# Words in place of bf16 parts: GpSimd's shift, correction and bias in a 16-head attention on Trainium2

## Chip, core and metric

One core of a Trainium2 chip runs the whole kernel. The metric is the device time of one execution in microseconds. Engines: TensorE (PE, weight loads PEld), VectorE (DVE), ScalarE (ACT), GpSimd (POOL), SyncE (SP), which issues most DMAs.

## What is computed

Input x is 16 x 1024 x 256. Causal attention with 16 heads of 16 dimensions, where every head's scores get a bias from the head before:

```python
for i in range(H):                       # 16 heads, one after the other
    q_rot = _apply_rotary(q[:, i], cos, sin)
    k_rot = _apply_rotary(k[:, i], cos, sin)
    att = jnp.einsum('btd,bsd->bts', q_rot, k_rot) * scale
    if cascade_bias is not None:
        att = att + cascade_w[i - 1] * cascade_bias
    att = jnp.where(causal, -jnp.inf, att)
    att = jax.nn.softmax(att, axis=-1)
    head_outputs.append(jnp.einsum('bts,bsd->btd', att, v[:, i]))
    cascade_bias = jnp.mean(att, axis=1, keepdims=True)
```

Then a projection, a residual and a layer norm, an expert layer (8 experts, each token goes to one) and a second residual and layer norm.

## The kernel before

The attention works in turns. A unit u is one pair of batch row and head (256 of them, four batch rows side by side), and a tile of 128 tokens is a block, eight per unit. Each unit is done twice. In turn u the scores are made with queries on the partitions: TensorE fills a bank with one piece (`fill_a`, L1250), VectorE adds the causal window and takes the row maximum (L1576, twelve pieces), ScalarE takes exp and the row sum (`exp_a`, L1445). Two turns later the scores are made again with keys on the partitions (`fill_b`, L1263 and the mask L1265), ScalarE takes exp (`exp_b`, L1455) with column sums, and TensorE multiplies by v (L1281). The second pass has no place for a per-row number in ScalarE's instruction, so what is subtracted from each row, the maximum and the logarithm of the sum, enters as extra rows of the stacked queries: `q_stack` and `k_stack` hold bf16 parts whose products add up to fp32 precision.

GpSimd makes these rows between the two passes, on tiles of 128 x 8 (one column per block):

- `guess_of` (L1937): an approximate logarithm of the row sum from its bits. ScalarE then takes egl = exp(-guess) (L1468).
- `parts_of` (L1944 to L1950): shift = neg_max - guess, split into three bf16 parts; each part is written in bf16 beside the fp32 value, so most steps come in pairs.
- `lack_of` (L1955 to L1971): ratio = row_sum * egl, the missing logarithm as a polynomial of d = ratio - 1 with terms up to d to the fourth, split in two parts.
- `bias_of` (L1925 to L1931), 240 times: column sums of the unit before in the same row, times the cascade weight, split into three parts.

All parts lie in `bits` (128 x 64, bf16). TensorE transposes it (`rows`, L1302, `bits` is the stationary operand), VectorE copies the result to `rowsT` (`rows_copy`, L1590), and SyncE sends it with two transfers to `q_stack` (shift, L2131) and `k_stack` (bias, L2135). The shift of unit u must be there for `fill_b(u, 0)`, the bias for `fill_a` of the unit four further on.

The order of every engine's work is written ahead by a planner, `timetable` (L357). It simulates the five engines with a cost for every kind of work: `ATTENTION` (L408) for the small kinds, `SIDE` (L334) for the rest, with due times counted back from ScalarE's fixed order (`due`, L590). Side work (projections and rotation of q and k, output projection, routing, experts) is placed between the attention's steps where the costs say that it fits. A changed cost can thus move any instruction of any queue, and the banks of the scores. Each engine takes its own list in order; semaphores alone hold it back. On GpSimd the list also has the rotation's steps (`qk_cross`, `qk_sin`, `qk_first`, `qk_third`, 1.2 to 1.5 us each) and the indirect DMAs (L2034, L2040, 1.0 us each). `small` counts up a semaphore after each small operation, and `pool.wait_ge(s_small, ev)` holds a dependent one until the count is reached.

Of the kernel before, what the change touches and what calls it, by code (L numbers as in the profile page):

```python
# [5 lines left out]
BF16 = mybir.dt.bfloat16  # L6
I32 = mybir.dt.int32
ALU = mybir.AluOpType
# [6 lines left out]
P = 128  # L15
# [23 lines left out]
def block_kernel(nc, x, xt, wqkv, wproj, wproj_t, cascade, gate, experts, ident_d, identb_d, mask_d, window_d, prefix_d,  # L39
# [7 lines left out]
    TB = T // P  # L47
# [8 lines left out]
    NPART = 3  # L56
# [6 lines left out]
    TURNED = (NPART + NSHIFT) * TB  # L63
# [10 lines left out]
    ROW = C + 1  # L74
    EPS = 1e-5
    LN2 = 0.6931471805599453
    WB = 512
    STRIP = 32
    TURN_AT = 3
# [277 lines left out]
    def timetable():  # L357
# [28 lines left out]
        def work(kind, key):  # L386
# [16 lines left out]
            if kind == "exp_b":  # L403
# [1 line left out]
                return busy, busy + 0.1  # L405
            return ATTENTION[kind]

        ATTENTION = dict(egl=(0.1, 0.2), biased=(1.28, 1.38), guess=(0.28, 0.3), parts=(1.05, 1.1), lack=(2.37, 2.4), rows=(0.18, 0.25), rows_copy=(0.16, 0.22),  # L408
                         o_move=(0.34, 0.42))

        def goes_on(w):
# [552 lines left out]
    with ctx:  # L964
        def sb(name, shape, dt=F32):
            return ctx.enter_context(nc.sbuf_tensor(name, shape, dt))
# [12 lines left out]
        identb = sb("identb", [P, P], BF16)  # L979
# [11 lines left out]
        w_cas = sb("w_cas", [P, NH - 1])  # L991
# [14 lines left out]
        parts = proj(NPARTS * NPART * WB // 2).bitcast(BF16).rearrange("p (a n c) -> p a n c", a=NPARTS, n=NPART)  # L1006
# [30 lines left out]
        lack = sb("lack", [P, TB])  # L1037
        shiftv = sb("shiftv", [P, TB])
        biasv = sb("biasv", [P, TB])
        rest = sb("rest", [P, 2, TB])  # L1040
        bits = sb("bits", [P, TURNED], BF16)
        rowsT = sb("rowsT", [TURNED, 2, P], BF16)
        o_sb = sb("o_sb", [P, 2, SLOTS, 2 * P])
        g_room = sb("g_room", [P, 2 * P])
# [132 lines left out]
        s_set_up = signal("s_set_up")  # L1177
# [5 lines left out]
        s_shifted, s_biased = signal("s_shifted"), signal("s_biased")  # L1183
        s_small = signal("s_small")
# [5 lines left out]
        s_rows, s_rows_out = signal("s_rows"), signal("s_rows_out")  # L1190
# [35 lines left out]
        def piece_room(bank, c):  # L1226

            return bank_ap(bank)[:, 0:PIECES[c][2] - PIECES[c][1]]

        def where(p):  # L1230

            base = (2 if p % 2 == 0 else 4) * WB
            return base, base + B_LONG[p]

        def tensor_program(engine):
# [50 lines left out]
            for stage in orders["PE"]:  # L1286
                    kind, n = stage.kind, stage.key
                    room = bank_ap(stage.bank) if stage.bank is not None else None
# [8 lines left out]
                    elif kind == "rows":  # L1297
# [228 lines left out]
        def vector_program(engine):  # L1526
# [34 lines left out]
            for stack in (q_stack, k_stack):  # L1561
                rows = stack[ROWS_QK:ROWS_B, :, :, :].rearrange("r a b t -> r (a b t)").bitcast(F32)
# [30 lines left out]
            for stage in orders["DVE"]:  # L1593
                    kind, n = stage.kind, stage.key
                    room = bank_ap(stage.bank) if stage.bank is not None else None
# [7 lines left out]
                    elif kind == "o_move":  # L1603
                        _, h, slot = coords(n)
# [88 lines left out]
                    elif kind == "f_logit":  # L1693
# [134 lines left out]
                    elif kind == "r_ids":  # L1828
                        dve.wait_ge(s["r_take"], nth["r_take", n])
                        if n >= 2:  # L1830
                            for r in range(RUN[n - 2]):
                                for q in range(BATCH):
# [9 lines left out]
                        ev = chained(engine.tensor_scalar(number[:, 1, :], number[:, 0, :], 0.0, float(2 * NTOK), ALU.is_equal,  # L1842
                                                          ALU.mult))
# [58 lines left out]
        def pool_program(engine):  # L1902
            pool = Line(engine)
            own = [0]

            def small(made):

                made.then_inc(s_small, 1)
                own[0] += 1
                return own[0]  # L1910

            def part(first, i):
                return bits[:, first + i * TB:first + (i + 1) * TB]

            shift_at, bias_at = NPART * TB, 0

            def bias_of(x_):

                w = x_ - 3
                h, left = coords(w)[1], rest[:, 1, :]  # L1920
# [3 lines left out]
                sums, weight = col_sum[:, w % 2, :], w_cas[:, h:h + 1]  # L1924
                small(engine.tensor_scalar(biasv[:, :], sums, weight, None, ALU.mult))  # L1925
                ev = small(engine.tensor_scalar(part(bias_at, 0), sums, weight, None, ALU.mult))
                pool.wait_ge(s_small, ev)
                small(engine.tensor_tensor(left, biasv[:, :], part(bias_at, 0), ALU.subtract))
                ev = small(engine.tensor_tensor(part(bias_at, 1), biasv[:, :], part(bias_at, 0), ALU.subtract))
                pool.wait_ge(s_small, ev)  # L1930
                engine.tensor_tensor(part(bias_at, 2), left, part(bias_at, 1), ALU.subtract).then_inc(s_biased, 1)  # L1931

            def guess_of(x_):
                u = x_ - 1
# [3 lines left out]
                                     0.0298 - 127 * LN2, ALU.mult, ALU.add).then_inc(s_guess, 1)  # L1938

            def parts_of(x_):  # L1940
                n, left = (x_ - 1) % 2, rest[:, 0, :]
                pool.wait_ge(s_rows, x_ - 1)
                pool.wait_ge(s_guess, x_)
                small(engine.tensor_tensor(shiftv[:, :], neg_max[:, n, :], guess[:, :], ALU.subtract))  # L1944
                ev = small(engine.tensor_tensor(part(shift_at, 0), neg_max[:, n, :], guess[:, :], ALU.subtract))
                pool.wait_ge(s_small, ev)
                small(engine.tensor_tensor(left, shiftv[:, :], part(shift_at, 0), ALU.subtract))
                ev = small(engine.tensor_tensor(part(shift_at, 1), shiftv[:, :], part(shift_at, 0), ALU.subtract))
                pool.wait_ge(s_small, ev)
                small(engine.tensor_tensor(part(shift_at, 2), left, part(shift_at, 1), ALU.subtract))  # L1950

            def lack_of(x_):
                n = (x_ - 1) % 2
# [5 lines left out]
                pool.wait_ge(s_small, ev_p)  # L1959
                ev_p = small(engine.tensor_tensor(poly[:, 1, :], poly[:, 0, :], poly[:, 0, :], ALU.mult))  # L1960
                pool.wait_ge(s_small, ev_d)
                small(engine.tensor_tensor(square[:, :], d_[:, :], d_[:, :], ALU.mult))
                pool.wait_ge(s_small, ev_p)
                ev = small(engine.tensor_scalar(poly[:, 0, :], poly[:, 1, :], 1 / 4, 7 / 18, ALU.mult, ALU.add))
                pool.wait_ge(s_small, ev)
                ev = small(engine.tensor_tensor(square[:, :], square[:, :], poly[:, 0, :], ALU.mult))
                pool.wait_ge(s_small, ev)
                small(engine.tensor_tensor(lack[:, :], square[:, :], d_[:, :], ALU.subtract))
                ev = small(engine.tensor_tensor(part(shift_at, NPART), square[:, :], d_[:, :], ALU.subtract))
                pool.wait_ge(s_small, ev)  # L1970
                engine.tensor_tensor(part(shift_at, NPART + 1), lack[:, :], part(shift_at, NPART),  # L1971
                                     ALU.subtract).then_inc(s_shifted, 1)

            crossed_at = {}
# [309 lines left out]
```

## Time and profile before

| | |
|---|---|
| median of 3 runs | 3284.02 us (3282.36 to 3284.48) |
| span of the profiled execution | 3342.7 us, 95190 instructions (the page gives no time around it) |
| busy: PE, DVE, ACT, POOL | 2958.7 (89%), 2740.2 (82%), 3049.1 (91%), 2145.9 (64%) us |
| attention at full rate | 84 to about 3090 us |
| granted clock of TensorE | 0.970 on average (2.4 GHz is 1.0) |

The profiled execution is 58.7 us longer than the median of the others. A row of waits reads: engine and line, what it waited for, the sum in us, how many times, the longest. A row of the timeline reads: start and duration in us, engine, line, operation, out<-in, and in brackets the idle time just before with what ended it. Times of the trace count from the span's start.

### The profile page before, as it was taken

What the parts mean: (1) busy time and instruction counts of PE and PEld (TensorE: products, weight loads), DVE (VectorE), ACT (ScalarE), POOL (GpSimd) and SP (SyncE); (2) the same over time, 40 slices, a digit from 0 to 9 for tenths busy, and PEclk for the clock granted to TensorE, in tenths of its full rate; (3) what the DMA queues carried; (4) which work ended last, traced back from release to release, by engine and by line L of the source; (5) the groups of instructions that cost most, each with busy time, mean ns of one, the idle gap of its engine ahead of it and who ended that gap; (6) DMA issues with size and microseconds to landing.
All of it is one profiled execution on the core that took longest, in us unless ns stands there. A gap on an engine that the chain in (4) does not pass through costs nothing. (4 is left out here: it accounts for less than half of the span.)

```text
span 3342.7 us, 95190 instructions
## 1 busy us (share of the span) xinstructions
PE 2958.7 (89%) x29668; PEld 1651.9 (49%) x29668; DVE 2740.2 (82%) x9904; ACT 3049.1 (91%) x8909; POOL 2145.9 (64%) x6194
## 2 busy tenths in 40 slices
PE   7899988998999889999999988999999998888765
PEld 3444444444455445555555544555555554555554
DVE  8677778877898888788899887888888988888844
ACT  4899999999999999999999998999999999999534
POOL 6577676776565577677566567667756654666356
PEclk8899999999999999999999999999999999999977
DMA  5333333332444333443454433344444332345454
GB/s 174 119 87 119 95 99 122 91 112 87 122 118 115 113 103 117 123 127 113 121 167 124 124 91 115 106 140 131 123 139 131 112 95 62 113 120 157 140 177 148
DMA packets 278427, 400.49 MB, mean 120 GB/s; under 512 B 62117, under 2 KB 177837, under 8 KB 277920
## 3 DMA queue, kind: packets, MB, share of 16 engines
q1 hardware_dynamic: 262672, 356.01, 35.9%
q0 software_dynamic: 14976, 37.34, 3.8%
q8 instruction: 236, 3.87, 0.5%
q14 instruction: 271, 2.22, 0.2%
q10 hardware_dynamic: 272, 1.05, 0.1%
HBM read 289.38 MB, written 104.40 MB: 118 GB/s over the span
## 5 line engine op out<-in xcount | busy, mean ns | idle before, releaser
L1445 ACT ACTIVATE att_a<-att_a,neg_max 128x128 f32<-128x128 f32 (+7 forms) x2048 | 1673.1, 817 | 32.8 <-DVE neg_max L1576 31.4
L1455 ACT ACTIVATE att_t<-scores 128x1024 f32<-128x1024 f32 (+7 forms) x2048 | 1400.6, 684 | 63.0 <-PE scores L1265 45.9
L1263 PE MATMUL scores<-q_stack,k_stack 104*128 104x512 bf16 (+3 forms) x3072 | 843.8, 333 | 129.1 <-ACT att_t L1455 107.9
L1281 PE MATMUL pv<-att_t,v_sb 128*32 128x256 f32 (+7 forms) x16384 | 725.9, 295 | 14.2 <-DVE o_sb L1607 8.8
L1576 DVE CUSTOM_DVE_ANT_0 att_a<-scores,window 128x512 f32<-128x512 f32 (+3 forms) x1020 | 593.0, 591 | 155.8 <-ACT att_a L1445 64.3
L1576 DVE CUSTOM_DVE_ANT_0 att_a<-side,window 128x512 f32<-128x512 f32 (+3 forms) x1028 | 586.9, 580 | 145.6 <-ACT att_a L1445 73.0
L1281 PEld LDWEIGHTS pv<-att_t,v_sb 128*32 128x32 f32 x16384 | 430.3, 110 | 357.1 <-issue 195.3
L1263 PEld LDWEIGHTS scores<-q_stack,k_stack 104*128 104x128 bf16 x3072 | 264.7, 98 | 508.1 <-ACT att_t L1455 304.4
L1250 PE MATMUL side<-k_stack,q_stack 99*128 99x512 bf16 (+3 forms) x1541 | 478.1, 333 | 38.9 <-DVE neg_max L1576 17.4
L1250 PE MATMUL scores<-k_stack,q_stack 99*128 99x512 bf16 (+3 forms) x1531 | 481.5, 336 | 32.9 <-DVE neg_max L1576 21.2
L1455 ACT ACTIVATION_READ_ACCUMULATOR att_t<-scores 128x1 f32 x2048 | 499.7, 244 | 0.0
L1445 ACT ACTIVATION_READ_ACCUMULATOR att_a<-att_a,neg_max 128x1 f32 x2048 | 496.1, 242 | 0.0
L1265 PE MATMUL scores<-identb,mask 128*128 128x128 bf16 x2048 | 451.5, 222 | 0.0
L1576 DVE CUSTOM_DVE_ANT_0 att_a<-scores,window,neg_max 128x512 f32<-128x512 f32 (+3 forms) x511 | 280.6, 549 | 19.7 <-remote 10.6
L1991 POOL TENSOR_TENSOR of_proj<-of_proj 128x512 f32<-128x512 f32 x120 | 163.4, 1361 | 207.4 <-DVE of_proj L1617 206.8
L1925 POOL TENSOR_SCALAR biasv<-col_sum,w_cas 128x8 f32<-128x8 f32 x240 | 86.5, 360 | 324.9 <-ACT att_t L1455 309.0
L1576 DVE CUSTOM_DVE_ANT_0 att_a<-side,window,neg_max 128x512 f32<-128x512 f32 (+3 forms) x513 | 278.8, 543 | 12.1 <-remote 7.8
L1576 DVE DVE_READ_ACCUMULATOR2_ANT neg_max<- 128x1 f32 x3072 | 252.8, 82 | 0.0
L1265 PEld LDWEIGHTS scores<-identb,mask 128*128 128x128 bf16 x2048 | 201.7, 98 | 88.3 <-issue 16.1
L1250 PEld LDWEIGHTS side<-k_stack,q_stack 99*128 99x128 bf16 x1541 | 143.1, 98 | 185.3 <-DVE neg_max L1576 60.3
L1250 PEld LDWEIGHTS scores<-k_stack,q_stack 99*128 99x128 bf16 x1531 | 142.1, 98 | 177.1 <-DVE neg_max L1576 63.9
L2040 POOL DMA_INDIRECT out<-runner_r,out_id x137 | 142.6, 1041 | 97.4 <-DVE runner_r L1898 43.4
(346 smaller groups left out, 5105.3 us busy)
## 6 DMA issues: line engine op xcount, KB each, us to landing
runner_r<-in_experts SPq DMA_DIRECT2D x137, 384.0 KB
of_proj<-in_xt SPq DMA_DIRECT2D x49, 1024.0 KB
qk_parts<-of_proj SPq DMA_DIRECT2D x128, 384.0 KB
q_stack<-qk_parts SPq DMA_DIRECT2D x256, 96.0 KB
k_stack<-qk_parts SPq DMA_DIRECT2D x256, 96.0 KB
q_stack<-qk_parts SPq DMA_DIRECT2D x256, 64.0 KB
k_stack<-qk_parts SPq DMA_DIRECT2D x256, 64.0 KB
head_out<-o_sb SPq DMA_DIRECT2D x252, 64.0 KB
```

What stands on the lines that cost most here:

```text
L1250: engine.matmul(piece_room(stage.bank, c), qs[0:ROWS_A, i * P:(i + 1) * P], ks[0:ROWS_A, low:high], start=True, stop=True).then_inc(s_a_fi ...
L1263: engine.matmul(scores[:, c0:c1], ks[0:ROWS_B, j * P:(j + 1) * P], qs[0:ROWS_B, j * P + c0 - base:j * P + c1 - base], start=True, stop=True)
L1265: engine.matmul(scores[:, base:base + P], mask[:, :], identb[:, :], start=False, stop=True, skip_group_check=True).then_inc(s_b_filled, 1)
L1281: made = engine.matmul(pv[32 * c:32 * c + 32, 0:2 * P].rearrange("p (n r) -> p n r", r=STRIP)[:, j:TB, :], lhsT, w[:, 0:TB - j, c * STRIP: ...
L1445: engine.activation(taken, taken, EXP, scale=-1.0, bias=neg_max[:, n, i:i + 1], accum_out=row_sum[:, n, i:i + 1]).then_inc(s_exp_a, 1)
L1455: engine.activation(att_t[:, ring:ring + end - base], scores[:, base:end], EXP, accum_out=col_sum[:, n, j:j + 1]).then_inc(s_exp_b, 1)
L1576: engine.tensor_tensor_reduce(out=att_a[:, ring + low:ring + high], in0=piece_room(stage.bank, c), in1=window[:, T - A_LONG[p] + low:T - A ...
L1925: small(engine.tensor_scalar(biasv[:, :], sums, weight, None, ALU.mult))
L1991: crossed_at[n] = small(engine.tensor_tensor(crossed, crossed, sine[:, cols], ALU.mult))
L2040: engine.indirect_dma_start(out=out.rearrange("b t c -> (b t) c"), out_offset=bass.IndirectOffsetOnAxis(ap=out_id[:, n[0] % 2, j:j + 1], a ...
```

## The change

`bits` (bf16) becomes `words` (fp32, same 128 x 64). A value is written once, in fp32, and its upper 16 bits, read as bf16 (`upper`), are the part: cut off and no longer rounded. TensorE's transposition reads the upper halves, which lie 4 bytes apart. The next part is the word minus its own upper half, again in one operation. Bias goes from five to three instructions, parts from five to three, and the correction from ten to seven, since its polynomial now ends with the third power and has a constant fitted for it. Three costs of the planner are changed.

```diff
+    GUESSED = 0.03
+    HALF_UP = 0.5 + 0.207 * GUESSED ** 2
...
-        ATTENTION = dict(egl=(0.1, 0.2), biased=(1.28, 1.38), guess=(0.28, 0.3), parts=(1.05, 1.1), lack=(2.37, 2.4), ...
+        ATTENTION = dict(egl=(0.1, 0.2), biased=(0.95, 1.0), guess=(0.28, 0.3), parts=(0.8, 0.85), lack=(2.0, 2.05), ...
...
-        bits = sb("bits", [P, TURNED], BF16)
+        words = sb("words", [P, TURNED])
...
+        def upper(first, n):
+            return words[:, first:first + n].bitcast(BF16)[:, 1::2]
...
-                        engine.transpose(room[0:TURNED, 0:P // 2].bitcast(BF16), bits[:, :], identb[:, :]).then_inc(s_rows, 1)
+                        engine.transpose(room[0:TURNED, 0:P // 2].bitcast(BF16), upper(0, TURNED), identb[:, :]).then_inc(s_rows, 1)
...
-            engine.memset(bits[:, :], 0.0).then_inc(s_set_up, 1)
+            engine.memset(words[:, :], 0.0).then_inc(s_set_up, 1)
...
-                small(engine.tensor_scalar(biasv[:, :], sums, weight, None, ALU.mult))
-                ev = small(engine.tensor_scalar(part(bias_at, 0), sums, weight, None, ALU.mult))
+                ev = small(engine.tensor_scalar(word(bias_at, 0), col_sum[:, w % 2, :], w_cas[:, h:h + 1], None, ALU.mult))
                 pool.wait_ge(s_small, ev)
-                small(engine.tensor_tensor(left, biasv[:, :], part(bias_at, 0), ALU.subtract))
-                ev = small(engine.tensor_tensor(part(bias_at, 1), biasv[:, :], part(bias_at, 0), ALU.subtract))
+                ev = small(engine.tensor_tensor(word(bias_at, 1), word(bias_at, 0), taken(bias_at, 0), ALU.subtract))
                 pool.wait_ge(s_small, ev)
-                engine.tensor_tensor(part(bias_at, 2), left, part(bias_at, 1), ALU.subtract).then_inc(s_biased, 1)
+                engine.tensor_tensor(word(bias_at, 2), word(bias_at, 1), taken(bias_at, 1), ALU.subtract).then_inc(s_biased, 1)
...
-                small(engine.tensor_tensor(shiftv[:, :], neg_max[:, n, :], guess[:, :], ALU.subtract))
-                ev = small(engine.tensor_tensor(part(shift_at, 0), neg_max[:, n, :], guess[:, :], ALU.subtract))
+                ev = small(engine.tensor_tensor(word(shift_at, 0), neg_max[:, n, :], guess[:, :], ALU.subtract))
                 pool.wait_ge(s_small, ev)
-                small(engine.tensor_tensor(left, shiftv[:, :], part(shift_at, 0), ALU.subtract))
-                ev = small(engine.tensor_tensor(part(shift_at, 1), shiftv[:, :], part(shift_at, 0), ALU.subtract))
+                ev = small(engine.tensor_tensor(word(shift_at, 1), word(shift_at, 0), taken(shift_at, 0), ALU.subtract))
                 pool.wait_ge(s_small, ev)
-                small(engine.tensor_tensor(part(shift_at, 2), left, part(shift_at, 1), ALU.subtract))
+                small(engine.tensor_tensor(word(shift_at, 2), word(shift_at, 1), taken(shift_at, 1), ALU.subtract))
...
-                ev_p = small(engine.tensor_scalar(poly[:, 0, :], ratio[:, :], -5 / 3, None, ALU.add))
-                ev_d = small(engine.tensor_scalar(d_[:, :], ratio[:, :], -1.0, None, ALU.add))
...
+                ev = small(engine.tensor_scalar(d_[:, :], ratio[:, :], -1.0, None, ALU.add))
                 pool.wait_ge(s_small, ev)
+                small(engine.tensor_scalar(poly[:, 0, :], d_[:, :], -1 / 3, HALF_UP, ALU.mult, ALU.add))
+                ev = small(engine.tensor_tensor(square[:, :], d_[:, :], d_[:, :], ALU.mult))
                 pool.wait_ge(s_small, ev)
+                ev = small(engine.tensor_tensor(poly[:, 1, :], square[:, :], poly[:, 0, :], ALU.mult))
                 pool.wait_ge(s_small, ev)
+                ev = small(engine.tensor_tensor(word(shift_at, NPART), poly[:, 1, :], d_[:, :], ALU.subtract))
+                pool.wait_ge(s_small, ev)
+                engine.tensor_tensor(word(shift_at, NPART + 1), word(shift_at, NPART), taken(shift_at, NPART),
                                      ALU.subtract).then_inc(s_shifted, 1)
```

## Rows read from the trace of the kernel before

**Rows 1.** Busy time by stretch: start:end, length, busy and count per engine, clock, DMA share, GB/s
```profile
84.00:3090.00 3006.00, 2734.81 (x28292) 1495.33 (x28291) 2521.45 (x9121) 2899.43 (x8538) 1964.82 (x5984) 0.98 0.39 115
...
3090.00:3343.00 253.00, 164.00 (x1159) 124.58 (x1147) 148.86 (x647) 112.10 (x300) 128.41 (x154) 0.84 0.50 154
```

**Rows 2.** Waits of ScalarE, 84 to 3090 us: sum in us, times, longest
```profile
ACT att_t L1455 <- PE scores L1265: 40.0, 50, 3.6
ACT att_a L1445 <- DVE neg_max L1576: 27.2, 35, 4.4
ACT egl L1468 <- POOL guess L1937: 15.5, 28, 1.7
```

**Rows 3.** Timeline of GpSimd, one turn: start us, duration us, instruction
```profile
1515.89 0.32 POOL L1925 TENSOR_SCALAR biasv<-col_sum,w_cas 128x8 f32<-128x8 f32 x1 [5.09 <-ACT att_t L1455]
1516.20 0.38 POOL L1926 TENSOR_SCALAR bits<-col_sum,w_cas 128x8 bf16<-128x8 f32 x1
1516.67 0.20 POOL L1928 TENSOR_TENSOR rest<-biasv,bits 128x8 f32<-128x8 f32 x1
...
1517.40 0.20 POOL L1937 TENSOR_SCALAR guess<-row_sum 128x8 f32<-128x8 int32 x1
1517.68 0.20 POOL L1944 TENSOR_TENSOR shiftv<-neg_max,guess 128x8 f32<-128x8 f32 x1
1517.84 0.20 POOL L1945 TENSOR_TENSOR bits<-neg_max,guess 128x8 bf16<-128x8 f32 x1
1518.12 0.20 POOL L1947 TENSOR_TENSOR rest<-shiftv,bits 128x8 f32<-128x8 f32 x1
...
1518.71 0.20 POOL L1955 TENSOR_TENSOR ratio<-row_sum,egl 128x8 f32<-128x8 f32 x1
1519.01 0.24 POOL L1957 TENSOR_SCALAR poly<-ratio 128x8 f32<-128x8 f32 x1
1519.33 0.23 POOL L1958 TENSOR_SCALAR d_<-ratio 128x8 f32<-128x8 f32 x1
1519.53 0.20 POOL L1960 TENSOR_TENSOR poly<-poly 128x8 f32<-128x8 f32 x1
...
1520.86 0.20 POOL L1971 TENSOR_TENSOR bits<-lack,bits 128x8 bf16<-128x8 f32 x1
```

**Rows 4.** Timeline of ScalarE, the same turn
```profile
1517.78 0.23 ACT L1468 ACTIVATE egl<-guess 128x8 f32<-128x8 f32 x1
```

**Rows 5.** Waits of TensorE's weight loads, 84 to 3090 us
```profile
PEld side L1302 <- POOL bits L1971: 30.0, 68, 1.6
PEld scores L1302 <- POOL bits L1971: 26.8, 63, 1.4
PEld scores L1263 <- DMA q_stack<-rowsT: 21.9, 29, 1.4
...
PEld scores L1250 <- DMA k_stack<-rowsT: 12.3, 27, 0.9
PEld side L1250 <- DMA k_stack<-rowsT: 10.6, 18, 1.6
```

**Rows 6.** Waits of SyncE's DMA queue, 84 to 3090 us
```profile
SPq L2131 <- DVE rowsT L1590: 767.1, 186, 10.9
```

**Rows 7.** Timeline of GpSimd, the last turn
```profile
3104.55 0.20 POOL L1971 TENSOR_TENSOR bits<-lack,bits 128x8 bf16<-128x8 f32 x1
```

**Rows 8.** Timeline of ScalarE, the last turn
```profile
3110.36 1.02 ACT L1455 ACTIVATE att_t<-scores 128x1024 f32<-128x1024 f32 x1 [1.17 <-PE scores L1265]
```

**Rows 9.** Instructions on the tile bits, 300 to 3000 us: durations in ns, min/median/max
```profile
L1947 POOL TENSOR_TENSOR rest<-shiftv,bits x228: 201/201/734, 306.9 to 2990.5; 128x8 f32<-128x8 f32 x114
...
L1302 PEld LDWEIGHTS side<-identb,bits x123: 106/106/106, 333.5 to 2983.0; 128*64 128x64 bf16 x123
```

**Rows 10.** Instructions of line 1415, weight loads: ns, min/median/max
```profile
L1415 PEld LDWEIGHTS side<-runner_r x584: 186/192/338, 1266.6 to 3297.5; 128*128 128x128 f32 x195
```

**Rows 11.** Instructions of line 1870, 300 to 3000 us: ns, min/median/max
```profile
L1870 DVE TENSOR_SCALAR runner_r<-runner_r x98: 326/348/2499, 1256.1 to 2997.0; 128x256 f32<-128x256 f32 x98
```

More of the change, by code:

```diff
@@ L406, in work @@
             return ATTENTION[kind]
-        ATTENTION = dict(egl=(0.1, 0.2), biased=(1.28, 1.38), guess=(0.28, 0.3), parts=(1.05, 1.1), lack=(2.37, 2.4), rows=(0.18, 0.25), rows_copy=(0.16, 0.22),
+        ATTENTION = dict(egl=(0.1, 0.2), biased=(0.95, 1.0), guess=(0.28, 0.3), parts=(0.8, 0.85), lack=(2.0, 2.05), rows=(0.18, 0.25), rows_copy=(0.16, 0.22),
                          o_move=(0.34, 0.42))
@@ L1036, in block_kernel @@
         poly = sb("poly", [P, 2, TB])
[L1037 to L1040, printed above, removed]
-        bits = sb("bits", [P, TURNED], BF16)
+        words = sb("words", [P, TURNED])
         rowsT = sb("rowsT", [TURNED, 2, P], BF16)
@@ L1910, in small, with word, taken @@
                 return own[0]
-            def part(first, i):
-                return bits[:, first + i * TB:first + (i + 1) * TB]
+            def word(first, i):
+                return words[:, first + i * TB:first + (i + 1) * TB]
+            def taken(first, i):
+                return upper(first + i * TB, TB)
             shift_at, bias_at = NPART * TB, 0
@@ L1919, in bias_of @@
                 w = x_ - 3
-                h, left = coords(w)[1], rest[:, 1, :]
+                h = coords(w)[1]
                 pool.wait_ge(s_rows, x_ - 1)
@@ L1923, in bias_of @@
                 pool.wait_ge(s_set_up, CASCADE)
-                sums, weight = col_sum[:, w % 2, :], w_cas[:, h:h + 1]
-                small(engine.tensor_scalar(biasv[:, :], sums, weight, None, ALU.mult))
-                ev = small(engine.tensor_scalar(part(bias_at, 0), sums, weight, None, ALU.mult))
+                ev = small(engine.tensor_scalar(word(bias_at, 0), col_sum[:, w % 2, :], w_cas[:, h:h + 1], None, ALU.mult))
                 pool.wait_ge(s_small, ev)
-                small(engine.tensor_tensor(left, biasv[:, :], part(bias_at, 0), ALU.subtract))
-                ev = small(engine.tensor_tensor(part(bias_at, 1), biasv[:, :], part(bias_at, 0), ALU.subtract))
+                ev = small(engine.tensor_tensor(word(bias_at, 1), word(bias_at, 0), taken(bias_at, 0), ALU.subtract))
                 pool.wait_ge(s_small, ev)
-                engine.tensor_tensor(part(bias_at, 2), left, part(bias_at, 1), ALU.subtract).then_inc(s_biased, 1)
+                engine.tensor_tensor(word(bias_at, 2), word(bias_at, 1), taken(bias_at, 1), ALU.subtract).then_inc(s_biased, 1)
             def guess_of(x_):
@@ L1940, in parts_of @@
             def parts_of(x_):
-                n, left = (x_ - 1) % 2, rest[:, 0, :]
+                n = (x_ - 1) % 2
                 pool.wait_ge(s_rows, x_ - 1)
                 pool.wait_ge(s_guess, x_)
-                small(engine.tensor_tensor(shiftv[:, :], neg_max[:, n, :], guess[:, :], ALU.subtract))
-                ev = small(engine.tensor_tensor(part(shift_at, 0), neg_max[:, n, :], guess[:, :], ALU.subtract))
+                ev = small(engine.tensor_tensor(word(shift_at, 0), neg_max[:, n, :], guess[:, :], ALU.subtract))
                 pool.wait_ge(s_small, ev)
-                small(engine.tensor_tensor(left, shiftv[:, :], part(shift_at, 0), ALU.subtract))
-                ev = small(engine.tensor_tensor(part(shift_at, 1), shiftv[:, :], part(shift_at, 0), ALU.subtract))
+                ev = small(engine.tensor_tensor(word(shift_at, 1), word(shift_at, 0), taken(shift_at, 0), ALU.subtract))
                 pool.wait_ge(s_small, ev)
-                small(engine.tensor_tensor(part(shift_at, 2), left, part(shift_at, 1), ALU.subtract))
+                small(engine.tensor_tensor(word(shift_at, 2), word(shift_at, 1), taken(shift_at, 1), ALU.subtract))
             def lack_of(x_):
@@ L1956, in lack_of @@
                 pool.wait_ge(s_small, ev)
-                ev_p = small(engine.tensor_scalar(poly[:, 0, :], ratio[:, :], -5 / 3, None, ALU.add))
-                ev_d = small(engine.tensor_scalar(d_[:, :], ratio[:, :], -1.0, None, ALU.add))
[L1959 to L1964, printed above, removed]
+                ev = small(engine.tensor_scalar(d_[:, :], ratio[:, :], -1.0, None, ALU.add))
                 pool.wait_ge(s_small, ev)
-                ev = small(engine.tensor_tensor(square[:, :], square[:, :], poly[:, 0, :], ALU.mult))
+                small(engine.tensor_scalar(poly[:, 0, :], d_[:, :], -1 / 3, HALF_UP, ALU.mult, ALU.add))
+                ev = small(engine.tensor_tensor(square[:, :], d_[:, :], d_[:, :], ALU.mult))
                 pool.wait_ge(s_small, ev)
-                small(engine.tensor_tensor(lack[:, :], square[:, :], d_[:, :], ALU.subtract))
-                ev = small(engine.tensor_tensor(part(shift_at, NPART), square[:, :], d_[:, :], ALU.subtract))
+                ev = small(engine.tensor_tensor(poly[:, 1, :], square[:, :], poly[:, 0, :], ALU.mult))
                 pool.wait_ge(s_small, ev)
-                engine.tensor_tensor(part(shift_at, NPART + 1), lack[:, :], part(shift_at, NPART),
+                ev = small(engine.tensor_tensor(word(shift_at, NPART), poly[:, 1, :], d_[:, :], ALU.subtract))
+                pool.wait_ge(s_small, ev)
+                engine.tensor_tensor(word(shift_at, NPART + 1), word(shift_at, NPART), taken(shift_at, NPART),
                                      ALU.subtract).then_inc(s_shifted, 1)
```

## The prediction

> **What bounds the kernel now.** I began with the busy times of three stretches [rows 1]. From 84 to 3090 us, the attention, ScalarE works 2899.4 of 3006 us (96%), TensorE 91%, VectorE 84%, GpSimd 65%. So ScalarE, with its sixteen exponentials per turn (one turn for each of the 256 pairs of batch row and head), bounds this stretch. After 3090 us its share falls to 44%; there the last projections and experts run, and the edited lines matter only in the first few us. A faster GpSimd can then win only what ScalarE waits: 3006 - 2899.4 = 106.6 us, 3.2% of the span, is the roof of any gain there.
>
> Second view, ScalarE's own waits in that stretch [rows 2]: 40.0 us for scores of TensorE, 27.2 us for row maxima of VectorE, and 15.5 us, in 28 waits of 0.55 us, for GpSimd's guess (L1468 needs L1937). Only the last names GpSimd; it could stand behind the others.
>
> Third view, one turn of GpSimd in order of time [rows 3]. Bias, guess, parts and correction are one chain of small instructions of 0.2 to 0.3 us on 8 columns. A pair with no wait between starts 0.16 us apart (L1944, L1945), a dependent one 0.28 us (L1945 to L1947). The turn takes 1515.89 to 1521.06 us. ScalarE's egl, which the correction needs, stands ready at 1518.01 [rows 4], 0.70 us ahead of L1955 at 1518.71.
>
> Fourth, who waits at the far end. The words go through TensorE's transposition (L1302), VectorE's copy and SyncE's two transfers to the stacks. TensorE's weight loads wait 56.8 us for L1971 and then 21.9 + 12.3 + 10.6 = 44.8 us, in 74 waits of 0.61 us on average, for rowsT to land [rows 5]. SyncE's queue stands 767.1 us, 186 times, on VectorE's copy of these rows [rows 6], with the next heads' stack loads queued behind it. It is mostly ahead of its work, so this is not time lost as it stands.
>
> **The change part by part.**
> Bias, 240 times: five instructions become three. Now L1925 to the start of the guess takes 1517.40 - 1515.89 = 1.51 us. After: one tensor_scalar (0.32 us and the 0.09 us until a dependent one starts), then two dependent steps of 0.28: 0.97 us. About -0.5.
> Parts, 256 times: five become three. Now L1944 to L1955 is 1.03 us; two pair steps (0.16 and 0.15) go: 0.72 us. -0.3.
> Correction, 256 times: ten become seven. Now 1518.71 to 1521.06, 2.35 us. After: product 0.30, d_ 0.32, linear factor 0.20, square 0.28, product 0.28, word 0.28, last word 0.20: 1.86 us. -0.5.
> Together -1.3 us of GpSimd per turn, 256 x 1.3 = some 330 us of its time, a little less of it busy. It costs and gives nothing by itself: GpSimd is idle for a third, and ScalarE's exponentials cover it. What counts is when the words are complete. In the turn shown the shorter bias and parts would bring L1955 to 1517.9, before egl's end at 1518.01, which then holds it: 0.15 us is lost there, and the words are earlier by 1.15. I take 1.1 us for most turns.
>
> First gain, the guess: bias runs ahead of the guess, so its 0.5 us is nearly the mean wait of 0.55. But some of the 28 waits are behind a long GpSimd operation and not behind the bias. I take half of 15.5: -8 us (ends 0 and -15).
> Second gain, the landings: 1.1 us is more than nearly each of the 74 waits, so some 40 us of TensorE's waiting goes. TensorE has 9% idle and its queue is in order, so most is absorbed; ScalarE's 40.0 + 27.2 us behind TensorE and VectorE have many other causes. I take a quarter of 44.8, some -10 us (ends 0 and -45, where all of it reached ScalarE). SyncE's queue is freed 1.1 us earlier per turn too; the stack loads behind it are covered by being ahead, and I give them nothing.
> Third, the last turn, where no other work covers the chain: the last word is complete at 3104.75 [rows 7], and ScalarE waits 1.17 us of TensorE until 3110.36 for the first scores that need it [rows 8]: -1 us.
>
> Costs. The transposition's weights become 16-bit values 4 bytes apart. No row has such a load: from below, the present one, 106 ns [rows 9]; nothing under that, since no column is saved. From above, the 32-bit load of 128 columns, 192 ns [rows 10]: +0.09 us x 256 = 22 us of TensorE's queue, of which a quarter would be 5 us on the end. I take 0 to the sum, since the present load has the same 64 columns, and keep +5 for the range. The Trainium skill (SBUF — State Buffer, on the 16-byte cachelines under Door 1) lets bf16 reads be strided up to 8 elements for free, here 2; by it the upper end would fall away. GpSimd reads the same halves as its second operand; its bf16 operand now (L1947) takes 0.20 us like the fp32 one (L1944), so 0, with the same reservation. The one memset on the wider tile, once before the attention, is hidden behind the first loads.
>
> A long operation of VectorE on SBUF, L1870, is 348 ns in the median and 2499 ns at most [rows 11], while GpSimd's small ones stretch to 734 (L1947) [rows 9]. The Trainium skill (GPSIMD Engine Reference, section 8, Key points) says that GpSimd's SBUF interfaces are shared with VectorE and contended by its two-port or two-input instructions. By that rule seven GpSimd instructions fewer per turn would take a few us off VectorE too, and the sum would be a little larger; I leave it out.
>
> The planner. The function timetable writes every engine's order from costs, and three of these costs change (1.28 to 0.95, 1.05 to 0.8, 2.37 to 2.0). All orders are therefore made anew, side jobs and banks included. The new costs stand to my 0.97, 0.72 and 1.86 as well as the old stood to 1.51, 1.03 and 2.35, so no order gets much worse informed. I put 0, with +-8 us for chance.
>
> Sum: -8 - 10 - 1 = -19 us on the profiled execution of 3342.7 us (its page gives its span and no time around it). That is 58.7 us above the median of the unprofiled runs, 3284.0; in their scale 19 x 3284/3343 is still 19, less a little for absorbed stalls: 3266 us, -0.55%. About 0.2%, 6.6 us, is what a measurement of this kernel can tell from no change.
>
> **The rivals.**
> Hidden (0.20). Words that come earlier only lengthen TensorE's and SyncE's slack, and each of ScalarE's waits is replaced by its neighbour, a row maximum that is late for another reason. For it: ScalarE's own rows name GpSimd for 15.5 us only. Against it: TensorE's 74 waits for landings. Time: 3284 +- 6.
> Reordered for the worse (0.12). The planner now sets L1302 earlier in TensorE's queue by the full 1.2 us that it saves, while on the chip egl or a long GpSimd operation holds the words back. TensorE stands at L1302, with score and pv products behind it. It waits 56.8 us now; if every turn adds 0.4 us, 100 us are added, a quarter reaches ScalarE, +25, less half of the gains: 3284 + 25 - 10 = 3299. It decides once the waits for L1971 double. For it: 131 such waits already. Against: the planner's new costs are above my estimates for parts and correction.
> All of it (0.12). The landings' 45 us and the guess's 15 reach ScalarE nearly fully, since a late turn delays the next one too: 3284 - 40 = 3244.
>
> **How the numbers follow.** My forecast, a gain of 8 to 30 us, has 0.56. Faster by over 0.2%: 0.56 + 0.12 = 0.68; within: 0.20; slower: 0.12. The range reaches from the full gain, 3244, to just above no change with the load's +5: 3287.
>
> **What would show it.** GpSimd busy some 320 us below its 1964.8, roughly 1650 us in the attention stretch. Right: ScalarE's wait for the guess under 8 us, TensorE's waits for rowsT under 15 us, ScalarE's idle time lower by some 19 us. Wrong: rowsT waits gone and ScalarE's idle time at 106 (hidden), or TensorE's waits for the last word over 100 us (reordered). A weight load at L1302 far from 106 ns would refute the cost of the stride.

## The result, and the profile after

The changed kernel takes 3261.78 us in the median (3259.49 to 3265.61), before 3283.91 us: ratio 0.9929, 95% interval 0.9917 to 0.9941. It is 22.1 us faster.

The profile of before that stands ahead of the prediction is of an unusually long execution (3342.7 us where the runs take 3284). The kernel before was therefore timed and profiled once more (ratio 0.9997, 0.9988 to 1.0006), and what follows is compared with that execution, of 3277.7 us, which I call before, again.

> The kernel before, unchanged, timed and profiled once more. All theories: 3284 us. It is there for its profile: the one shown ahead of the prediction spans 3342.7 us, 59 more than the median, and if this one spans some 3282 us, ScalarE's idle time between 84 us and the end of the attention should be lower than the 106.6 us shown, some 70 us; the comparison of waits with the changed kernel then goes by this profile.

Page of the changed kernel:

```profile
span 3258.5 us, 93407 instructions
...
PE 2933.3 (90%) x29668; PEld 1635.9 (50%) x29668; DVE 2696.4 (83%) x9899; ACT 3037.6 (93%) x8916; POOL 1808.7 (56%) x4434
```

Busy time of the stretch from 84 to 3000 us of before, again, columns as in [rows 1]:

```profile
84.00:3000.00 2916.00, 2668.18 (x27819) 1456.22 (x27819) 2478.73 (x8943) 2844.93 (x8393) 1923.28 (x5878) 0.99 0.39 116
```

The same stretch of the changed kernel:

```profile
84.00:3000.00 2916.00, 2693.80 (x28101) 1468.95 (x28101) 2462.04 (x9041) 2868.68 (x8487) 1617.16 (x4214) 0.99 0.41 118
```

GpSimd is 306 us less busy, and in the same 2916 us ScalarE does 23.8 us more work: its idle time falls from 71.1 to 47.3 us, as much as the whole gain. Whom it waited for shows where that came from. Before, again, against [rows 2]:

```profile
ACT att_a L1445 <- DVE neg_max L1576: 27.6, 37, 4.2
ACT att_t L1455 <- PE scores L1265: 25.9, 36, 3.6
ACT egl L1468 <- POOL guess L1937: 14.1, 24, 1.6
```

and the changed kernel (84 to 3000 us, sum, times, longest):

```profile
ACT att_t L1456 <- PE scores L1266: 24.6, 30, 4.2
ACT att_a L1446 <- DVE neg_max L1577: 17.3, 29, 2.6
...
ACT egl L1469 <- POOL guess L1938: 2.1, 5, 0.6
```

The guess gave 12.0 us, the row maxima 10.3, the scores 1.3. One turn of GpSimd in the changed kernel, beside [rows 3]:

```profile
1504.75 0.31 POOL L1928 TENSOR_SCALAR words<-col_sum,w_cas 128x8 f32<-128x8 f32 x1 [0.56 <-ACT att_t L1456]
1505.14 0.20 POOL L1930 TENSOR_TENSOR words<-words 128x8 f32<-128x8 f32 x1
1505.42 0.20 POOL L1932 TENSOR_TENSOR words<-words 128x8 f32<-128x8 f32 x1
1505.70 0.20 POOL L1938 TENSOR_SCALAR guess<-row_sum 128x8 f32<-128x8 int32 x1
1505.98 1.27 POOL L1992 TENSOR_TENSOR of_proj<-of_proj 128x512 f32<-128x512 f32 x1
1507.20 0.20 POOL L1945 TENSOR_TENSOR words<-neg_max,guess 128x8 f32<-128x8 f32 x1
...
1507.92 0.20 POOL L1954 TENSOR_TENSOR ratio<-row_sum,egl 128x8 f32<-128x8 f32 x1
1508.21 0.24 POOL L1956 TENSOR_SCALAR d_<-ratio 128x8 f32<-128x8 f32 x1
1508.53 0.20 POOL L1958 TENSOR_SCALAR poly<-d_ 128x8 f32<-128x8 f32 x1
1508.80 0.20 POOL L1959 TENSOR_TENSOR square<-d_ 128x8 f32<-128x8 f32 x1
...
1509.64 0.20 POOL L1965 TENSOR_TENSOR words<-words 128x8 f32<-128x8 f32 x1
```

Bias to guess takes 0.95 us, parts 0.72, correction 1.92. But here the planner puts a rotation step of 1.27 us (L1992) between guess and parts: a piece of what was saved is spent on side work at once. Side work stands at this place in 118 of the 256 turns, in the order of before in 82.

At the far end, waits of TensorE's weight loads from 84 to 3000 us, of before, again:

```profile
PEld side L1302 <- POOL bits L1971: 29.5, 69, 1.6
PEld scores L1302 <- POOL bits L1971: 28.0, 67, 1.1
PEld scores L1263 <- DMA q_stack<-rowsT: 20.3, 32, 0.9
PEld side L1250 <- DMA k_stack<-rowsT: 13.9, 24, 1.6
PEld scores L1250 <- DMA k_stack<-rowsT: 13.7, 30, 1.2
```

The same view of the changed kernel:

```profile
PEld side L1303 <- POOL words L1965: 24.1, 46, 0.9
PEld scores L1303 <- POOL words L1965: 23.9, 44, 1.3
PEld side L1251 <- DMA k_stack<-rowsT: 22.7, 33, 1.7
...
PEld scores L1251 <- DMA k_stack<-rowsT: 10.5, 20, 1.7
PEld scores L1264 <- DMA q_stack<-rowsT: 9.0, 14, 1.7
```

The waits for landings are nearly what they were, 47.9 and 42.2 us. The words come earlier, yet TensorE waits for the transfers nearly as long.

### The profile page after: what moved, and what is told of

Its sections match the earlier page's. It is cut to its first block, busy times and chain, and to the rows that moved or that the text cites. A ratio compares the mean times of both kernels' runs of the same rounds, so it can differ in the third digit from the quotient of the medians.

```text
span 3258.5 us, 93407 instructions
## 1 busy us (share of the span) xinstructions
PE 2933.3 (90%) x29668; PEld 1635.9 (50%) x29668; DVE 2696.4 (83%) x9899; ACT 3037.6 (93%) x8916; POOL 1808.7 (56%) x4434
## 4 chain that ended last, share of the span: by engine, by line
PE 35%; ACT 29%; DVE 13%; issue 12%; DMA 4%; SPq 4%; POOL 4%; ACTq 0%; DVEq 0%; POOLq 0%
ACT att_a L1446 14%; ACT att_t L1456 13%; PE scores L1264 9%; PE pv L1282 6%; DVE att_a L1577 6%; PE scores L1251 3%; PE side L1251 3%; PE side L1314 2%; SPq L2074 2%; PE scores L1314 2%; PE scores L1266 2%; DMA k_stack<-rowsT 1%; PE scores L1416 1%; PE side L1341 1%; PE scores L1341 1%
## 5 line engine op out<-in xcount | busy, mean ns | idle before, releaser
L1446 ACT ACTIVATE att_a<-att_a,neg_max 128x128 f32<-128x128 f32 (+7 forms) x2048 | 1747.7, 854 | 22.3 <-DVE neg_max L1577 21.7
L1456 ACT ACTIVATE att_t<-scores 128x1024 f32<-128x1024 f32 (+7 forms) x2048 | 1480.8, 723 | 28.9 <-PE scores L1266 28.2
L1577 DVE CUSTOM_DVE_ANT_0 att_a<-scores,window 128x512 f32<-128x512 f32 (+3 forms) x1053 | 609.5, 590 | 161.4 <-ACT att_a L1446 92.7
L1577 DVE CUSTOM_DVE_ANT_0 att_a<-side,window 128x512 f32<-128x512 f32 (+3 forms) x995 | 569.0, 582 | 142.1 <-ACT att_a L1446 81.9
L1456 ACT ACTIVATION_READ_ACCUMULATOR att_t<-scores 128x1 f32 x2048 | 580.9, 284 | 0.0
L1446 ACT ACTIVATION_READ_ACCUMULATOR att_a<-att_a,neg_max 128x1 f32 x2048 | 572.4, 279 | 0.0
L1264 PEld LDWEIGHTS scores<-q_stack,k_stack 104*128 104x128 bf16 x3072 | 257.0, 98 | 513.8 <-ACT att_t L1456 332.9
L1251 PE MATMUL scores<-k_stack,q_stack 99*128 99x512 bf16 (+3 forms) x1575 | 489.2, 332 | 15.7 <-DVE neg_max L1577 8.3
L1251 PE MATMUL side<-k_stack,q_stack 99*128 99x512 bf16 (+3 forms) x1497 | 468.7, 332 | 34.3 <-DMA k_stack<-rowsT 13.1
L1928 POOL TENSOR_SCALAR words<-col_sum,w_cas 128x8 f32<-128x8 f32 x240 | 78.0, 325 | 410.9 <-ACT att_t L1456 394.7
```

Of the source, the lines that this page charges most:

```text
L1251: engine.matmul(piece_room(stage.bank, c), qs[0:ROWS_A, i * P:(i + 1) * P], ks[0:ROWS_A, low:high], start=True, stop=True).then_inc(s_a_fi ...
L1264: engine.matmul(scores[:, c0:c1], ks[0:ROWS_B, j * P:(j + 1) * P], qs[0:ROWS_B, j * P + c0 - base:j * P + c1 - base], start=True, stop=True)
L1446: engine.activation(taken, taken, EXP, scale=-1.0, bias=neg_max[:, n, i:i + 1], accum_out=row_sum[:, n, i:i + 1]).then_inc(s_exp_a, 1)
L1456: engine.activation(att_t[:, ring:ring + end - base], scores[:, base:end], EXP, accum_out=col_sum[:, n, j:j + 1]).then_inc(s_exp_b, 1)
L1577: engine.tensor_tensor_reduce(out=att_a[:, ring + low:ring + high], in0=piece_room(stage.bank, c), in1=window[:, T - A_LONG[p] + low:T - A ...
L1928: ev = small(engine.tensor_scalar(word(bias_at, 0), col_sum[:, w % 2, :], w_cas[:, h:h + 1], None, ALU.mult))
```

## The experiments

Two questions: do the shorter operations or the new order of the queues give the 22 us, and if the operations, through which wait? All ratios are against the kernel before on the same chip. A difference in us from the changed kernel is one of medians of different sessions; from the ratios it comes out within 3 us of it.

### Operations or order

The planner's three new costs move 2187 of the 7466 stages in TensorE's queue, 523 of 1886 in GpSimd's. The two halves of the change can be had alone.

```diff
 # new_ops_old_costs: the changed kernel, with
-        ATTENTION = dict(egl=(0.1, 0.2), biased=(0.95, 1.0), guess=(0.28, 0.3), parts=(0.8, 0.85), lack=(2.0, 2.05), ...
+        ATTENTION = dict(egl=(0.1, 0.2), biased=(1.28, 1.38), guess=(0.28, 0.3), parts=(1.05, 1.1), lack=(2.37, 2.4), ...
```

> The changed kernel's instructions with the three planner costs of before, so every queue has the order of before. Theory (the chain is shorter, words come earlier): most of the 22 us gain stays, 3260 to 3270 us. Rival (the gain is the planner's new order): 3284 us, no change from before. The difference between the two is the order's part alone.

3264.11 us, ratio 0.993 (0.9917 to 0.9944). The short operations in the old order give the whole gain. The two orders reach it in different ways, as the last exp of the attention shows, in before, again, in new_ops_old_costs and in the changed kernel:

```profile
3075.11 0.59 ACT L1455 ACTIVATE att_t<-scores 128x512 f32<-128x512 f32 x1
...
3052.45 0.59 ACT L1456 ACTIVATE att_t<-scores 128x512 f32<-128x512 f32 x1
...
3041.16 0.59 ACT L1456 ACTIVATE att_t<-scores 128x512 f32<-128x512 f32 x1
```

With the order of before the attention ends at 3053.0 in place of 3075.7 us, and what follows it takes 203.5 us in place of 202.0. In the changed kernel it ends at 3041.7, another 11 us earlier, but the rest takes 216.8 us, since more side work is left for it (TensorE works 138.6 us there, 131.2 in new_ops_old_costs). The new order gains in one place what it loses in the other.

```diff
 # old_ops_new_costs: the kernel before, with
-        ATTENTION = dict(egl=(0.1, 0.2), biased=(1.28, 1.38), guess=(0.28, 0.3), parts=(1.05, 1.1), lack=(2.37, 2.4), ...
+        ATTENTION = dict(egl=(0.1, 0.2), biased=(0.95, 1.0), guess=(0.28, 0.3), parts=(0.8, 0.85), lack=(2.0, 2.05), ...
```

> The instructions of before in the order of the changed kernel (its three costs). Theory (shorter chain): no gain, 3284 us, or up to 15 us slower, since this order puts the transposition where the words are not yet complete. Rival (new order): 3262 us, like the changed kernel.

3364.72 us, ratio 1.0241 (1.0227 to 1.0255): 78 us slower, where both theories had expected at most 15. The new order alone is a loss, and a large one. Its waits of TensorE's weight loads, 84 to 3000 us:

```profile
PEld scores L1302 <- POOL bits L1971: 116.6, 116, 2.3
PEld side L1302 <- POOL bits L1971: 112.8, 102, 2.4
```

TensorE stands 229 us at the transposition, four times as long as before: this order has it where, on average, only the shorter chain is done.

### Latency, occupancy, and what the planner knows

Small instructions that compute nothing needed were put at two places of the changed kernel, first with the planner's costs as they are.

```diff
 # idle_after_words
                 engine.tensor_tensor(word(shift_at, NPART + 1), ...).then_inc(s_shifted, 1)
+                pool.wait_ge(s_set_up, READY)
+                pool.wait_ge(s_small, own[0])
+                for k in range(5):
+                    ev = small(engine.tensor_tensor(spare[:, k, :], minus_half[:, :], minus_half[:, :], ALU.mult))
+                    pool.wait_ge(s_small, ev)
```

> The changed kernel with five small dependent GpSimd instructions of 4 columns (about 1.4 us) behind the last word of each turn, after the signal to TensorE: GpSimd is as busy as before, while the words come as early as after the change. Theory (latency of the words): within 5 us of 3262. Rival (GpSimd was too busy; side jobs of it profit): back to some 3280 us.

3303.37 us, ratio 1.0051 (1.0037 to 1.0065), 41 us over the changed kernel. The words are not later by their own chain, so the latency theory as I had put it is wrong here, and the cost is also twice what the rival expected. In ScalarE's waits it is the guess that moved most, from 2.1 to 21.9 us: GpSimd comes late to the next things in its queue, and so the words of the next turn are late too, by 0.27 us on average (measured from the unit's last exp of the first pass).

```profile
ACT egl L1470 <- POOL guess L1939: 21.9, 38, 1.6
```

The same loop with four passes, ahead of that last instruction:

> The changed kernel with four such dependent instructions (about 1.1 us) ahead of the last word of each turn, same order of every queue as the changed kernel: the words come about as late as before. Theory (latency of the words): the gain is lost, 3275 to 3290 us, and TensorE waits for rowsT as long as before. Rival (occupancy or order): like the run with the same work behind the words.

3380.43 us, ratio 1.0283 (1.0269 to 1.0297), far above what any theory had given: 118 us more for 1.13 us a turn (289 us in all), with 258.8 us of waits at the transposition. The landings, 25.8 us, did not grow. TensorE's waits, 84 to 3000 us:

```profile
PEld scores L1304 <- POOL words L1971: 133.2, 116, 2.3
PEld side L1304 <- POOL words L1971: 125.6, 107, 2.4
```

Then both once more, with the planner told.

```diff
 # late_word_planned: idle_before_last_word, with
-lack=(2.0, 2.05)
+lack=(3.13, 3.18)
 # idle_after_planned: idle_after_words, with (busy, finished)
-lack=(2.0, 2.05)
+lack=(3.3, 2.05)
```

> The kernel with four dependent instructions (1.13 us) ahead of the last word, now with the planner's cost of the correction raised by the same 1.13 us. Theory A (what costs is a word that is later than its place in TensorE's queue): nearly all of the 118 us of the unplanned version come back, 3275 to 3290 us, since the chain is about as long as before the change. Theory B (a longer chain costs by its length, planned or not): 3350 us or more.

3272.54 us, ratio 0.996 (0.9946 to 0.9974): 108 of the 118 us come back. The last word is as late as before the change (5.41 us behind the last exp of the first pass, 5.25 before), and the kernel is still 12 us faster than before. Its last exp of the attention:

```profile
3073.85 0.59 ACT L1457 ACTIVATE att_t<-scores 128x512 f32<-128x512 f32 x1
```

The attention ends at 3074.4 us, only 1.3 earlier than before and 32.7 later than in the changed kernel. So within the attention the longer chain costs all that the change had gained there, planned or not; the whole kernel loses less because this order leaves less for the end (198.6 us behind the attention, 216.8 in the changed kernel). Where the rest of the 12 us comes from is open.

> The kernel with five instructions (1.30 us) behind the last word, with the planner told that GpSimd is busy for so much longer while the words come at the same time. Theory A (a GpSimd that is behind its plan delays the bias, the guess and the side jobs): from 3303 back to 3262 to 3270 us. Theory B (GpSimd's time itself is scarce): stays near 3300 us.

3267.54 us, ratio 0.9951 (0.9937 to 0.9965): 36 of the 41 us come back. GpSimd is nearly as busy as before the change (1864.6 us from 84 to 3000, before, again, 1923.3), and the gain is mostly there. The attention even ends a little earlier than in the changed kernel, at 3038.1 us, with 226.4 us behind it:

```profile
3037.51 0.59 ACT L1457 ACTIVATE att_t<-scores 128x512 f32<-128x512 f32 x1
```

In the attention GpSimd's time is not scarce; what costs is a last word that comes late, and above all falling behind the plan. In the whole kernel a length that the planner knows costs 11 and 6 us over the changed kernel, and the same length unannounced 118 and 41 us. Each is one order of the queues, so a few us of it can be that order's own.

### Which part, in the order of before

All the following have exactly the queues of before. Old operations write their bf16 results into the upper halves of the wide tile.

```diff
 # short_bias_only: parts_of and lack_of as before, each result by
-                    part(first, i)
+                    taken(first, i)
 # short_rest_only: bias_of as before in the same manner, parts_of and lack_of as changed
```

> In the order and with the costs of before: only the bias is shortened (five to three instructions), parts and correction have the old instructions, written as bf16 into the upper halves of the same wide tile. 0.46 of the 1.21 us go. If the three parts count alike by length: 22.7 x 0.46 / 1.21 = 9 us, 3277 us. If the guess's waits behind the bias carry the gain: 15 us or more, 3270 us. If only the last word's time carries it, the same 9 us or less.

3264.97 us, ratio 0.9944 (0.9931 to 0.9958). The shorter bias alone gives 18 us. ScalarE's wait for the guess is 4.2 us. That looked like the guess.

> The complement of the run with the short bias: order and costs of before, the bias with its five old instructions, parts and correction shortened (0.75 of the 1.21 us). Theory G (the gain comes with the guess, which stands behind the bias): little gain, 3279 to 3284 us, and ScalarE still waits some 14 us for the guess. Theory L (length of the chain up to the last word): 0.75 / 1.21 of 22 us, 3270 us. If it too reaches 3265, either shortening is enough alone and GpSimd only has to catch up somewhere in the turn.

3266.76 us, ratio 0.995 (0.9936 to 0.9963): 16 us without the bias. Theory G, little gain, falls. What happened is close to the last sentence of what was expected: either shortening is nearly enough alone.

Two runs with the short bias and two small dependent instructions more (0.56 us), on one side of the guess and on the other:

```diff
 # idle_before_guess: at the end of bias_of; idle_after_guess: in parts_of, after its wait for s_guess
+                pool.wait_ge(s_set_up, READY)
+                pool.wait_ge(s_small, own[0])
+                for k in range(2):
+                    ev = small(engine.tensor_tensor(spare[:, k, :], minus_half[:, :], minus_half[:, :], ALU.mult))
+                    pool.wait_ge(s_small, ev)
```

> The short bias alone, order of before, with two small dependent instructions (0.56 us) behind the bias's signal and ahead of the guess: bias words early, guess and last word as late as before or 0.1 us later. Theory G: the gain of 20 us is gone, 3283 to 3290 us. Theory B (the bias's own words or its signal carry it): 3265 us.

3283.95 us, ratio 1.0005 (0.9996 to 1.0014): the gain is gone.

> The short bias alone, order of before, with the same two instructions ahead of the parts, behind the guess: the guess stays early, the last word is as late as before. Theory G: the gain stays, 3265 to 3270 us, and ScalarE's wait for the guess stays at some 4 us. Theory L: 3283 us or more, like the run with the idle ahead of the guess.

3281.68 us, ratio 0.9997 (0.9988 to 1.0006): gone as well, though the guess stays earlier (wait 8.6 us against 15.1). So an earlier guess is not enough. The run does not tell what the guess is worth by itself, since the last word is 0.20 us later in it than in the kernel before (5.45 against 5.25). All with the order of before, from the waits of 84 to 3000 us (the last word: `side` and `scores` added):

| kernel | waits for the last word | for the guess | for landings | attention ends | ratio |
|---|---|---|---|---|---|
| before, again | 57.5 | 14.1 | 47.9 | 3075.7 | 0.9997 |
| idle ahead of the guess | 62.0 | 15.1 | 50.7 | 3080.7 | 1.0005 |
| idle behind the guess | 88.8 | 8.6 | 53.0 | 3075.8 | 0.9997 |
| short bias only | 19.0 | 4.2 | 44.3 | 3056.5 | 0.9944 |
| short rest only | 4.4 | 9.0 | 40.7 | 3063.6 | 0.9950 |
| all short (new_ops_old_costs) | 1.8 | 3.1 | 43.4 | 3053.0 | 0.9930 |

TensorE's waits for the last word, with the idle instructions behind the guess, and with the short bias only:

```profile
PEld side L1308 <- POOL words L1982: 45.8, 86, 1.6
PEld scores L1308 <- POOL words L1982: 43.0, 81, 1.9
...
PEld scores L1307 <- POOL words L1976: 9.7, 23, 1.2
PEld side L1307 <- POOL words L1976: 9.3, 24, 1.1
```

The rows behind its last line, waits of TensorE's weight loads in new_ops_old_costs:

```profile
PEld scores L1264 <- DMA q_stack<-rowsT: 23.1, 32, 1.2
PEld side L1251 <- DMA k_stack<-rowsT: 10.8, 24, 0.9
PEld scores L1251 <- DMA k_stack<-rowsT: 9.5, 26, 0.9
...
PEld side L1303 <- POOL words L1965: 1.0, 2, 0.7
PEld scores L1303 <- POOL words L1965: 0.8, 1, 0.8
```

In this order the gain goes with two waits together, TensorE's for the last word and ScalarE's for the guess, and it saturates: once TensorE mostly finds the words ready, a further 0.75 us of shortening (from short bias only to all short) gives 0.14%, which the intervals do not tell from nothing. The column of landings hardly moves. Why, a mean over the 256 turns shows, each measured from the end of the unit's last exp of the first pass: from before, again, to all short, the last word is complete at 5.25 and then 4.15 us, 1.10 earlier, but the transposition starts at 5.63 and then 5.47, only 0.16 earlier. It has its place in TensorE's queue behind score and pv products, and copy and transfers follow it. In the order of the changed kernel the last word is complete at 4.44 and the transposition starts at 5.03. There TensorE still waits 48.0 us for the last word, with the same gain: in that order the transposition itself stands earlier, and the size of this wait says little by itself.

### Meant as a shorter chain still

```diff
 # interleaved_steps: the changed kernel, with parts_of ending after word 0, and lack_of beginning
+                pool.wait_ge(s_small, first_at[x_])
+                second = small(engine.tensor_tensor(word(shift_at, 1), word(shift_at, 0), taken(shift_at, 0), ALU.subtract))
                 pool.wait_ge(s_eguess, x_)
                 ev = small(engine.tensor_tensor(ratio[:, :], row_sum[:, n, :], egl[:, :], ALU.mult))
+                pool.wait_ge(s_small, second)
+                small(engine.tensor_tensor(word(shift_at, 2), word(shift_at, 1), taken(shift_at, 1), ALU.subtract))
                 pool.wait_ge(s_small, ev)
                 ev = small(engine.tensor_scalar(d_[:, :], ratio[:, :], -1.0, None, ALU.add))
...
-parts=(0.8, 0.85), lack=(2.0, 2.05)
+parts=(0.28, 0.33), lack=(2.1, 2.15)
```

> The changed kernel with the second and third word of the shift moved into the correction, between its dependent steps (same instructions, new sequence, costs 0.28 and 2.1 in place of 0.8 and 2.0): about 0.4 us less until the last word, told to the planner. If a planned shortening of the last word is worth little (old and new costs gave 3264 and 3262): 3255 to 3262 us. If the length of the chain counts as 22.7 us for 1.21: 7 us faster, 3255 us. The order is new again, which can move it by some 5 us either way.

3254.55 us, ratio 0.9921 (0.9908 to 0.9935), the lowest of the study, but its interval overlaps that of the change (0.9917 to 0.9941). A gain of 0.1% over the changed kernel is possible and not shown. Nor was the last word earlier: it is complete at 4.69 us on average, in the changed kernel at 4.44, and the attention ends at 3041.6 us in place of 3041.7. From guess to last word the shortest turn takes 2.79 us in place of 2.91. So this run says nothing of a shorter chain.

## Why the prediction was right, and where a step failed

The forecast of 3266 us, faster, holds: 3261.8, a gain of 22 against 18. Its largest step did not happen as given, though, and another made up for it. Step by step:

**The lengths.** The bias was foreseen at 0.97 us and takes 0.95 in the turn shown; parts 0.72 and 0.72; correction 1.86 and 1.92, since the square starts 0.27 us after the linear factor and not 0.20. GpSimd's busy time was to fall by some 320 us and fell by 306. VectorE, for which the prediction left a few us out of its sum, is busy 2723.8 us in the whole of new_ops_old_costs and 2739.7 in before, again, with the same queues and 9904 instructions each; no run tells what this is worth. The words were to be 1.1 us earlier: 1.10 in the order of before. In the changed kernel it is 0.81 (5.25 to 4.44), because the planner fills some of the room with side work.

**The guess**, -8 with ends 0 and -15: ScalarE's wait fell by 12.0 us, to 2.1 where under 8 was asked. The wait fell as foreseen, and by more than the term; what it gave of the time alone was not separated, as the run with the idle instructions behind the guess shows. So the term is a little small as a wait; the shortened parts and correction also clear GpSimd's queue, as short_rest_only with 9.0 shows.

**The landings**, -10: this step failed. It said that 1.1 us is more than nearly each of the 74 waits and that TensorE's waits for rowsT would fall under 15 us. They are 42.2. I had carried the earlier word straight through to the transfers and had not charged the place of the transposition in TensorE's own queue, although the step itself calls that queue in order. What the runs show in its place, in the order of before, is the wait at the transposition itself, 57.5 to 1.8 us, with score and pv products queued behind it. ScalarE's waits for row maxima and scores did fall by 11.6 us, close to the 10: the sum came out by luck, for another reason than the one given. In the changed kernel's own order the transposition starts 0.60 us earlier and TensorE's wait at it is 48.0 us; why the waits for landings stay at 42.2 us there too, and what each wait carries of the 11.6, was not separated.

**The last turn**, -1: the wait of [rows 8], 1.17 us, is 0.32 in the changed kernel, but the shorter chain did not do that. The same instruction in before, again, in new_ops_old_costs and in the changed kernel:

```profile
3067.59 1.02 ACT L1455 ACTIVATE att_t<-scores 128x1024 f32<-128x1024 f32 x1 [1.52 <-PE scores L1265]
...
3044.94 1.02 ACT L1456 ACTIVATE att_t<-scores 128x1024 f32<-128x1024 f32 x1 [1.52 <-PE scores L1266]
...
3034.53 1.02 ACT L1456 ACTIVATE att_t<-scores 128x1024 f32<-128x1024 f32 x1 [0.32 <-PE scores L1266]
```

In the order of before the last word is 0.53 us earlier with the short operations (3.35 against 3.88 us behind the last exp of the first pass), and both the transposition (4.10) and this exp (8.72) start at the same distance as ever. It is the failed step of the landings once more. The new order alone, with the long operations (old_ops_new_costs), already has 0.37 us there.

**The stride**, 0 with an end at +5: confirmed. The weight load with values 4 bytes apart takes 107 ns in the median, in [rows 9] 106. The free stride that the Trainium skill gives (SBUF — State Buffer, the cachelines under Door 1) agrees with it. Instructions on the tile words, ns, min/median/max:

```profile
L1303 PEld LDWEIGHTS scores<-identb,words x121: 106/107/129, 306.6 to 2998.7; 128*64 128x64 bf16 x121
```

**The planner**, put at 0 +-8: with the new operations 3264 against 3262, right in the sum. It is a sum of two effects that the prediction did not have: the attention ends 11.3 us earlier, and what follows takes 13.3 us longer. And the rival of a worse order was priced far too low. I had given 25 us for TensorE doubling its waits at L1302. When the order and the operations do not fit, those waits are 229 us, 172 more than before, and the cost is 78: nearly half of the added wait reaches the end, where the prediction took a quarter. The change does not meet this case because costs and operations were changed together.

**Hidden** was wrong by 22 us. **All of it**, 40 us, was too much: the waits for landings, its larger part, stayed.

## What to carry to other kernels

Where every queue's order is written ahead from costs, shorten an operation and its cost together, and look for the gain in the waits at the next fixed place of a queue, not at the end of the chain: here words 1.10 us earlier moved the transposition by 0.16. A cost that is too low is much worse than a long operation that is planned for (118 us against 11 for the same 1.13 us a turn). Look at the end of the stretch as well as at the whole time: in that planned run the attention ended 32.7 us later, and a shorter rest hid most of it. When two parts of a change each give nearly all of the gain alone, test them alone and together before crediting either.

## What was not expected

A `tensor_tensor` of GpSimd on 128 x 8 values takes 0.20 us with fp32 and with bf16 operands or results, a `tensor_scalar` 0.20 to 0.38 in the turns shown. One that depends on a `tensor_tensor` starts 0.28 us after it; removing one of an independent pair saves 0.16. GpSimd, 66% busy before (1923 of 2916 us) and 55% after, was thus no bound by its share, and 1.3 us more per turn in its queue still cost 41 us when it came unplanned.
